# A tokenizer, attention and mixture-of-experts kernel: the operations of its prologue in another order

### What is the reference?

```python
# 1. rows K (16 x 128 x 1024), from x (16,128,64,2), log_dt, Lambda
Wc = Wc * num * _reciprocal(den * Lam, EPS)
K = einsum('chn,hnl->chl', Wc, exp(dt_Lambda * pos)).real
# 2. a linear layer whose weight is masked in 32x32 blocks
block_mask = mask.reshape(nb, 32, kb, 32).sum(axis=(1, 3)) > 0
h = K + layernorm(K) @ (weight * repeat(block_mask)).T
# 3. a base layer, and 8 low-rank experts gated by a sparsemax router
y = layernorm(h)
base_out = y @ W_base.T + b_base
weights = sparsemax(y @ W_router.T + b_router)
out = h + base_out + einsum('bser,bse,ero->bso', y @ lora_A, weights, lora_B)
```

### What does the change do?

Every engine's list of prologue calls is put in another order. The same calls are made, with the same operands. One table of tile 3, which was computed by one call of both functions, now has its exponentials and its sines apart. The loop and the tail are untouched.

```diff
--- before.py
+++ after.py
@@ -525,65 +525,92 @@
                 experts()
 
             dt_transposes()
+            x_transposes(0)
             block_sums(0)
             block_sums(1)
+            block_sums(2)
+            block_sums(3)
             wa_transposes(0)
-            x_transposes(0)
-            block_sums(2)
             wa_transposes(1)
-            block_sums(3)
             wa_transposes(2)
+            pe.wait_ge(rt_in, 16)
+            pe.transpose(small[:, HALF - rt_rows:HALF], rt_stage, ident[0:rt_rows, 0:rt_rows]).then_inc(rt_t, 1)
             block_sums(4)
+            block_sums(5)
             k_transposed(0)
-            wa_transposes(3)
-            block_sums(5)
             block_sums(6)
             block_sums(7)
+            wa_transposes(3)
             wa_transposes(4)
             x_transposes(1)
             wa_transposes(5)
             pe.wait_ge(kt_lo, 1)
             wa_rows_ready(NWT // 2)
-            first_attention(0, range(0, 2))
+            first_attention(0, (0,))
+            first_attention(0, (1,))
             wa_transposes(6)
-            first_attention(0, range(2, 4))
+            first_attention(0, (2,))
+            first_attention(0, (3,))
             wa_transposes(7)
-            first_attention(0, range(4, 6))
-            pe.wait_ge(rt_in, 16)
-            pe.transpose(small[:, HALF - rt_rows:HALF], rt_stage, ident[0:rt_rows, 0:rt_rows]).then_inc(rt_t, 1)
-            x_transposes(2)
+            first_attention(0, (4,))
+            first_attention(0, (5,))
+            first_attention(0, (6,))
+            first_attention(0, (7,))
+            wa_rows_ready(NWT)
+            first_attention(1, (0,))
             wb_half(0)
             wb_half(1)
-            first_attention(0, range(6, KC))
+            first_attention(1, (1,))
+            first_attention(1, (2,))
+            first_attention(1, (3,))
+            wb_half(2)
+            wb_half(3)
             k_transposed(1)
-            wa_rows_ready(NWT)
-            first_attention(1, range(KC), {0: 2, 2: 3, 3: 4, 4: 5, 6: 6, 7: 7})
+            wb_half(4)
+            wb_half(5)
+            first_attention(1, (4,))
+            first_attention(1, (5,))
+            wb_half(6)
+            wb_half(7)
+            first_attention(1, (6,))
+            first_attention(1, (7,))
             wb_half(8)
-
+            wb_half(9)
+            x_transposes(2)
             pe.wait_ge(h2_ready, 1)
             pe.wait_ge(kt_lo, 2)
-            half = {1: 9, 2: 10, 3: 11, 4: 12, 5: 13, 6: 14}
-            for k in range(KC):
-                attention(1, k)
-                if k == KC // 2 - 1:
-                    pe.wait_ge(kt_turned, 2)
-                    h2_transposes(0, 0)
-                if k in half:
-                    wb_half(half[k])
+            attention(1, 0)
+            attention(1, 1)
+            attention(1, 2)
+            wb_half(10)
+            wb_half(11)
+            attention(1, 3)
+            wb_half(12)
+            pe.wait_ge(kt_turned, 2)
+            h2_transposes(0, 0)
+            wb_half(13)
+            attention(1, 4)
+            attention(1, 5)
+            attention(1, 6)
+            wb_half(14)
             wb_half(15)
+            attention(1, 7)
             pe.wait_ge(h2t_lo, 1)
             pe.wait_ge(cat_lo, 1)
             lora_router(0)
             pe.wait_ge(wb_high, 2 * NWT)
             pe.wait_ge(wb_low, 2 * NWT)
-            for k in range(KC):
-                if k == KC // 2:
-                    k_transposed(2)
-                if k == KC - 3:
-                    x_transposes(3)
-                if k == KC - 2:
-                    gated_transpose(0)
-                base(0, k)
+            base(0, 0)
+            base(0, 1)
+            base(0, 2)
+            base(0, 3)
+            k_transposed(2)
+            gated_transpose(0)
+            base(0, 4)
+            base(0, 5)
+            base(0, 6)
+            base(0, 7)
+            x_transposes(3)
             pe.wait_ge(lorb_lo, 1)
             pe.wait_ge(hwt_lo, 1)
             experts()
@@ -741,61 +768,65 @@
 
             act.wait_ge(ldt_in, 16)
             act.activation(junk[:, 0:1], ldt[:, 0:1], ACT.Exp)
+            q_sines(0)
+            q_tanh(0)
+            x_rows_twice(0)
+            exponentials(0)
+            sines(0)
+            q_sines(1)
+            sines(1)
             act.wait_ge(consts_in, 16)
             wa_centre(0)
-            x_rows_twice(0)
-            q_tanh(0)
-            exponentials(0)
-            q_sines(0)
-            sines(0)
+            wa_centre(1)
+            wa_centre(2)
             wa_copies(0)
-            sines(1)
-            q_sines(1)
-            wa_centre(1)
             wa_copies(1)
-            wa_centre(2)
             wa_copies(2)
             wa_centre(3)
+            k_high(0)
+            exponentials(1)
+            wa_copies(3)
             x_rows_twice(1)
+            wa_copies(4)
+            x_rows_twice(2)
             q_tanh(1)
-            exponentials(1)
-            k_high(0)
-            wa_copies(3)
-            wa_copies(4)
             wa_copies(5)
             wa_copies(6)
-            x_rows_twice(2)
             wa_copies(7)
+            exponentials(2)
+            k_sum(0)
+            k_deviation(0)
             wb_highs(0)
             wb_highs(1)
-            k_high(1)
-            for i in range(2, 6):
-                wb_highs(i)
-            k_sum(0)
-            k_deviation(0)
-            wb_highs(6)
-            wb_highs(7)
+            wb_highs(2)
+            wb_highs(3)
             act.wait_ge(lora_in, 16 * KC)
             act.wait_ge(rt_copied, 1)
             act.activation(wr[:, :, 0, :], cat_raw, ACT.Copy).then_inc(cat_hi, 1)
+            wb_highs(4)
+            wb_highs(5)
+            k_high(1)
+            wb_highs(6)
+            wb_highs(7)
+            sines(2)
             wb_highs(8)
-            exponentials(2)
+            wb_highs(9)
             h2_centre(0, 0)
-            wb_highs(9)
             wb_highs(10)
-            sines(2)
             wb_highs(11)
+            h2_deviation(0, 0)
             wb_highs(12)
+            wb_highs(13)
             h2_high(0)
-            for i in range(13, 2 * NWT):
-                wb_highs(i)
+            x_rows_twice(3)
+            wb_highs(14)
+            wb_highs(15)
+            exponentials(3)
             k_sum(1)
             k_deviation(1)
-            h2_deviation(0, 0)
+            sines(3)
             act.wait_ge(lorb_in, 16)
             act.activation(lb_hi[:, :], lb_raw[:, :], ACT.Copy).then_inc(lorb_hi, 1)
-            x_rows_twice(3)
-            exp_and_sin(3)
             k_high(2)
             gated_high(0)
             h2_centre(1, 1)
@@ -897,15 +928,14 @@
             wa_lows(1)
             wa_centre(4)
             wa_centre(5)
-            wa_lows(3)
             wa_centre(6)
             wa_centre(7)
+            wa_lows(3)
+            wa_lows(5)
             table_b(1)
-            wa_lows(5)
-            parameters(1)
-
             pool.wait_ge(cat_hi, 1)
             pool.tensor_tensor(wr[:, :, 1, :], cat_raw, wr[:, :, 0, :].bitcast(F), ALU.subtract).then_inc(cat_lo, 1)
+            parameters(1)
             pool.wait_ge(tab_phase, 4)
             table_b(2)
             pool.wait_ge(lorb_hi, 1)
@@ -1221,77 +1251,76 @@
             mask_sums(0)
             signs()
             dec_and_turn()
-            wa_mask(0)
-            mask_sums(1)
+            phases(0)
             q_arguments(0)
-            phases(0)
-            reciprocal_of_tanh(0)
             q_arguments(1)
             phases(1)
-            wa_mask(1)
+            reciprocal_of_tanh(0)
+            mask_sums(1)
             mask_sums(2)
             mask_sums(3)
+            mask_sums(4)
+            wa_mask(0)
+            reciprocal_of_norm(0)
+            wa_mask(1)
+            v_factors(0)
+            decay_b(0)
+            wa_mask(2)
+            mask_sums(5)
+            mask_sums(6)
             wa_lows(0)
-            wa_mask(2)
-            reciprocal_of_norm(0)
-            decay_b(0)
-            mask_sums(4)
-            v_factors(0)
+            table_v(0)
+            mask_sums(7)
             wa_mask(3)
-            table_v(0)
             wa_lows(2)
-            mask_sums(5)
             wa_mask(4)
-            mask_sums(6)
             wa_mask(5)
-            mask_sums(7)
             wa_mask(6)
+            wa_mask(7)
             k_low(0)
             k_turn(0)
-            wa_mask(7)
             wa_lows(4)
+            phases(2)
+            wa_lows(6)
+            v_factors(1)
             decay_b(1)
-            v_factors(1)
-            table_v(1)
-            wa_lows(6)
             wa_lows(7)
-            reciprocal_of_tanh(1)
-
             dve.wait_ge(rt_t, 1)
             dve.tensor_copy(cat_raw[:, :, E * R:CAT],
```

(25 more changed lines are left out.)

### What did one profiled run look like?

How to read it: one execution, slowest core, us unless ns; L and a number is a source line. 1 busy time by engine, 2 the same in 40 slices (tenths; PEclk the granted TensorE clock), 3 DMA queues, 4 the chain that set the end, 5 groups by cost and what they waited for, 6 DMA issues and landing times.

```text
span 527.4 us, 7434 instructions
## 1 busy us (share of the span) xinstructions
PE 482.6 (91%) x2467; PEld 408.0 (77%) x2467; DVE 410.9 (78%) x866; ACT 256.1 (49%) x469; POOL 125.7 (24%) x110
## 2 busy tenths in 40 slices
PE   2256978979999999999999999999999999999995
PEld 2155757868888888888888888888888888888884
DVE  7989966898888988888888888888878888864241
ACT  3763385956463644546464636363645546223200
POOL 0577952631020303030303020110303030303020
PEclk9996989989999999999999999999999999999999
DMA  8995013022212112120304030212121120303011
GB/s 288 402 312 104 2 41 125 1 57 73 80 47 80 45 48 77 40 85 10 114 0 116 9 93 31 82 42 80 45 70 57 40 81 20 101 15 107 1 40 40
DMA packets 28763, 40.82 MB, mean 77 GB/s; under 512 B 10760, under 2 KB 21192, under 8 KB 28744
## 3 DMA queue, kind: packets, MB, share of 16 engines
q1 hardware_dynamic: 28368, 40.49, 25.3%
q10 hardware_dynamic: 376, 0.10, 0.1%
HBM read 23.80 MB, written 16.78 MB: 77 GB/s over the span
## 4 chain that ended last, share of the span: by engine, by line
PE 86%; DVE 6%; issue 2%; ACT 2%; DMA 1%; POOL 1%; SPq 0%; DVEq 0%; POOLq 0%
PE acc_b L455 36%; PE acc_a L455 33%; PE turnp L439 5%; PE small L479 4%; PE turnp L448 3%; PE small L481 1%; DMA mask_raw<-in_L_attn_mask 1%; PE acc_b L420 1%; DVE wa_raw L1015 1%; PE acc_b L399 1%; DVE mask_sum L1006 1%; PE xps L429 1%; DVE wa_lo L1023 0%; ACT L710 0%; ACT junk L708 0%
## 5 line engine op out<-in xcount | busy, mean ns | idle before, releaser
L917 POOL TENSOR_TENSOR h<-h,st 128x1024 f32<-128x1024 f32 x16 | 30.3, 1895 | 331.0 <-PE turnp L448 331.0
L455 PE MATMUL acc_a<-wa_hi,x_hi 128*128 128x512 f32 x256 | 84.3, 405 | 0.5 <-DVE h L1145 0.5
L455 PE MATMUL acc_b<-wb_hi,x_hi 128*128 128x512 f32 x256 | 84.6, 407 | 0.0
L455 PE MATMUL acc_a<-wa_lo,x_hi 128*128 128x512 f32 x256 | 81.6, 395 | 0.0
L455 PE MATMUL acc_b<-wb_lo,x_hi 128*128 128x512 f32 x256 | 81.3, 394 | 0.0
L455 PE MATMUL acc_a<-wa_hi,x_lo 128*128 128x512 f32 x256 | 81.3, 394 | 0.0
L455 PE MATMUL acc_b<-wb_hi,x_lo 128*128 128x512 f32 x256 | 80.9, 392 | 0.0
L455 PEld LDWEIGHTS acc_a<-wa_hi,x_lo 128*128 128x128 f32 x256 | 48.7, 190 | 10.5
L455 PEld LDWEIGHTS acc_a<-wa_lo,x_hi 128*128 128x128 f32 x256 | 48.9, 191 | 10.2
L455 PEld LDWEIGHTS acc_b<-wb_lo,x_hi 128*128 128x128 f32 x256 | 48.5, 190 | 10.5
L455 PEld LDWEIGHTS acc_b<-wb_hi,x_lo 128*128 128x128 f32 x256 | 48.5, 189 | 10.6
(11 more groups left out here) (201 smaller groups left out, 936.5 us busy)
## 6 DMA issues: line engine op xcount, KB each, us to landing
h<-rows_out SPq DMA_DIRECT2D x16, 512.0 KB, 3.2
out<-h SPq DMA_DIRECT2D x15, 512.0 KB
rows_out<-b_sb SPq DMA_DIRECT2D x56, 128.0 KB, 2.3
mask_raw<-in_L_attn_mask SPq DMA_DIRECT2D x8, 512.0 KB, 9.6
wa_raw<-in_L_attn_weight SPq DMA_DIRECT2D x8, 512.0 KB, 10.2
wb_raw<-in_L_ffn_W_base SPq DMA_DIRECT2D x8, 512.0 KB, 14.9
rows_out<-tmp SPq DMA_DIRECT2D x8, 128.0 KB, 2.3
xn<-in_x SPq DMA_DIRECT2D x15, 64.0 KB
```

Of the source, the lines that this page charges most:

```text
L455: return pe.matmul(cols, a, rows, start=first, stop=last)
L917: pool.tensor_tensor(h2[par][:, :], h2[par][:, :], st2[:, par, 1:2].to_broadcast([P, L]), ALU.subtract)\
```

### How fast was the old version?

| | |
|---|---|
| time, median of 3 runs | 529.68 us (529.33 to 531.19) |
| span of the profiled execution | 527.4 us |
| PE busy | 482.6 us (91%) |
| DVE busy | 410.9 us (78%) |
| ACT busy | 256.1 us (49%) |
| POOL busy | 125.7 us (24%) |
| PE busy from 0 to 50, 50 to 110 and 110 to 400 us | 20.2, 50.9 and 290.0 us |
| DVE busy from 0 to 50 and 50 to 110 us | 43.7 and 46.6 us |

### What happened to the run time?

The kernel now needs 0.95% less time.

The changed kernel took 525.29 us (median of 4 runs, 525.07 to 525.94), the kernel before in the same job 530.43 us: a ratio of 0.9905, with a 95% interval of 0.9883 to 0.9927. It is 5.1 us faster. The profiled execution took 525.41 us, with a span of 523.6 us, against 527.4 before.

The account below looks back on a forecast made before the run. It took TensorE as busy without a break from about 110 us, and before that mostly waiting for VectorE. Terms +0.5, -1, -3.5 and +1 summed to about 3 us less: 526.7 us, between 521.5 and 531.5.

Parts of the forecast that it names:

- From about 110 us on TensorE is busy without a break, so the change can only move the moment at which the loop gets going: Loop: TensorE has the same work in any order for the weights and three tiles; only the loop's start can move.
- Up to the first attention product nothing, or 0 to 1 us later: Opening: VectorE's first 48 us hold nearly the same calls, TensorE's half turned last still waits; 0 to 1 us later.
- The two more table loads: Opening, ScalarE: sine and hyperbolic tangent now alternate, costing two more table loads of 1.28 us.
- In the middle a gain of 1 us, from statistics that no longer end last: Before tile 0's attention residual: early statistics no longer end last but delay the first base-weight eviction about 4 us; gain 1 us.
- At the end 3 to 4 us for the gate: Prologue's end: gates no longer wait for tile 0's deviation, removing TensorE's 3.19 us wait and slow clock; gain 3 to 4 us.
- GpSimd's second parameters hold VectorE up and cost 1 to 3 us, partly hidden: From near 70 us: VectorE's reciprocal inside these 13.6 us may hold back base rows 1 to 3 us, partly hidden.
- The rival that put the time at 533 us: VectorE stands 4 us at the reciprocal, 2 at the later tanh, stopping TensorE; no gate gain. Slower by over 0.5%: 0.15.

### Why was the prediction right, and which of its steps were not?

The prediction was 526.7 us, in a range of 521.5 to 531.5; the time is 525.3. The gain was put at 3 us and measured as 5.1. The direction and nearly the size were right, but in part by luck: the stages up to the loop gained 12.2 us where the sum had 3, the first step of the loop lost 7.6 us that the sum did not have, and the two errors nearly cancel.

In what follows, "put back" means that one part of the changed kernel has the order of before again. Moments count from VectorE's first mask sum, because the first mask block lands at another time in each profile. The loop is entered with the transposes of h, and the table product of tile 3 is the `k_transposed` of its first step.

**Main cause.** The changed kernel is 5.1 us faster because TensorE waits less for VectorE and ScalarE and gets through its prologue up to the router of tile 0 in 80.6 instead of 87.7 us (from VectorE's first mask sum), and keeps 4.6 us of these 7.1. Three parts of the new order carry it, and they back each other up: the opening; the early statistics of tile 0; the early deviation and gates. With all three put back the kernel took 529.6 us: 4.4 us of the gain were gone. With the opening alone put back it took 526.9; with the statistics alone 525.3; with the deviation and gates alone 525.0; with these two 525.7. No single one is needed for the measured time except, in part, the opening.

**The balance, by stages of TensorE's queue.** After less before: to the last half tiles turned ahead of the first attention product -0.7 us; from there to the attention of tile 1 27.7 became 22.7, or -5.1; the stage to the router 18.4 became 17.1, or -1.3; router to the entry of the loop 21.5 became 16.3, or -5.1; entry to the table product of tile 3 11.8 became 17.2, or +5.4; that product to the first base product 3.6 became 5.9, or +2.2, at the lower clock. The sum is -4.6 us, against -5.1 timed. From there to the end the profiles before and after take the same 397.4 us.

**"From about 110 us on TensorE is busy without a break, so the change can only move the moment at which the loop gets going": wrong.** The change moved that moment by 12.2 us and opened a break behind it: 5.22 us at 115 us, and a stretch at the lower clock. These 7.6 us stand in no term of the sum.

**Up to the first attention product nothing, or 0 to 1 us later: wrong.** It came 0.7 us sooner. The step had TensorE's wait for the low part behind the masks as it was, 3.16 us; it was 0.45 us, since 3.07 us of waiting now stood ahead of the half tiles before them. With TensorE's work bunched like this the clock was up from the third attention product on and the first six took 2.0 us; before, all six started at the lower clock and took 2.7. With the opening alone put back, the attention of tile 1 came 3.0 us later and the time rose by 1.6 us by the medians: 1.5 us ahead of the last turned half tiles, 0.7 by the clock of the six products, and 0.6 by the turning of the router weight, which that kernel has in a place where neither of the two others has it. The two more table loads did come, but off the path.

**In the middle a gain of 1 us, from statistics that no longer end last: the mechanism was right, the size was not.** The waits of 1.49 and 1.81 us before the attention of tile 1 went away. The stage was 5.1 us shorter in place of 1. The prediction had taken off about 4 us by which the statistics hold back the first eviction of the base weight. This cost nothing: the first high part was written from 59.1 to 60.2 us, and VectorE came free for its low part only at 59.7. With the statistics put back, the attention of tile 1 was 4.5 us later, though the time stayed at 525.3. Moved alone in the kernel before they gave 2.1 us.

**At the end 3 to 4 us for the gate: it was 5.1 us, and more than that was given back.** TensorE no longer waited 3.19 us for the gate, nor ran slowly behind it. But it then reached the table product of tile 3 before VectorE had made the table, and stood for 5.22 us. VectorE was late because three small operations took 2.34, 1.98 and 2.38 us instead of 0.29, 0.28 and 0.23, each ending with a GpSimd operation: GpSimd's mean and bias additions for tiles 0 and 1, which before came 8.4 us apart, now ran in one piece. With these additions held until the three operations were done, the kernel took 520.7 us, 4.6 us less. The sum has no term for this. With the deviation and gates put back instead, a pause of 5.4 us stood at the gate and the time was the same: between the router and the loop the change only moved a pause.

**GpSimd's second parameters hold VectorE up and cost 1 to 3 us, partly hidden: right.** They started at 65.92 us and not near 70. VectorE stood 3.58 and 0.80 us for them, and TensorE 1.62.

**The rival that put the time at 533 us** had VectorE stand 4 us at these parameters and 2 us more behind them, with nothing won at the gate. The first stop nearly came as it said, and the second was 0.80 us, but TensorE lost only 1.62 us by them, in a part of the prologue that had become shorter by more. The stop that cost most, also VectorE standing for GpSimd, lay in the loop.

**Two explanations that fell.** That the gates gain by being clear of GpSimd: with GpSimd's additions held back from the gates in the kernel before, the gates took 2.9 instead of 5.8 us and the time stayed at 530.1. That putting back the statistics costs nothing because GpSimd's parameters set the end: the trace shows instead that a later VectorE met one slowed small operation in place of three, and had made up its delay of 1.95 us soon after. This is not the whole of it. With GpSimd's additions held, putting back the statistics still cost only 0.1 us at the first base product of the loop (1.6 by the medians): the table product came 1.7 us later, but behind a pause of 1.00 us in place of 2.16, and at the full clock.

**Open.** How much of the gain is the opening's is not known to better than 2 us: with it put back the profile loses 3.6 us, up to 0.6 of them by the router weight's place, and the median 1.6. The profiled execution was the slowest of four, 528.34 us, and why it was slower than the others is not known. So how strongly the parts back each other up is open as well: put back in two pieces they cost 2.0 us and together 4.4 by the medians, 4.3 and 5.3 by the profiles. What takes up the loss of the statistics and of the gate, each alone, is seen: the pause ahead of the table product of tile 3 shrinks. What the opening adds to it was not followed.

### What carries over to other kernels?

Where the queues of two engines are nearly equally long, look past the wait that goes away: here 5.1 us won up to the loop came back as a 5.2 us pause inside its first step, plus 2.2 us behind it, mostly at the lower clock, and one wait that held GpSimd's large additions away from VectorE's small operations was worth 4.6 us. Undo the parts of a change together as well as apart: three parts that carried 4.4 us looked worth 1.6, 0 and 0 one at a time. Count the times of two profiles from a common event before reading a difference of a microsecond, and look where the profiled execution lies among the timed ones.

### What did the runs show of the hardware that I had not expected?

- VectorE operations of 64 or 128 elements per partition took up to 2.4 us while GpSimd ran additions of 1024 elements, and the next began when GpSimd's ended (within 0.2 us). With the additions held until 101.92 us, a VectorE product of 1024 elements with an input in PSUM kept its 1.2 us beside them (1.23 us at 101.92), and the sum of two tables in SBUF behind it took 3.06 in place of 1.23.
- It works the other way round too: GpSimd's bias addition took 3.27 us in the kernel before, beside a VectorE addition of two tables in SBUF that itself took 1.91 us in place of 1.23. Elsewhere it took 2.40 to 2.56 us.
- With 0.45 us of waiting right ahead of the last turned half tiles, two of the attention products behind them ran at the lower clock; with 3.9 us of it, in the kernel with the opening put back, all of the first six. But the wait right ahead does not decide it alone: with the statistics early in the kernel before it was 4.39 us, and the clock was up for the sixth.
- The first mask block landed up to 1.3 us apart in profiles of nearly the same kernels, and everything behind it moved along.
